# First attention as a slot pipeline: the probabilities turned by VectorE blocks and a trip through DRAM

## What was changed

The first attention is written anew as a pipeline of slots. In slot t each engine does its part for several tiles at once: the scores, row maximum and exponentials of tile t+1, the turn of tile t, the copy and split of tile t-6 and the weighing of tile t-7. Projections of q, k and v and the outputs are spread over the slots and share two PSUM banks as a ring.

The eight transposes on TensorE are gone. ScalarE writes the exponentials in a permuted order, VectorE transposes all 32 x 32 blocks of a tile in one instruction, one transfer stores the 512 KB of the tile to DRAM, and four fetches, each to 32 partitions, bring it back turned. ScalarE then copies the high part and GpSimd subtracts for the low part (VectorE does so for two tiles at the end). The weights of the next pass are loaded and split by parts inside the slots, some copies of it on ScalarE. The bias of the output is put into the sum by transfers.

```diff
-            def turn(half, i):
-                pe.wait_ge(exp_done, half * tiles + i + 3)
-                for half_tile in range(2):
-                    use = turn_use(i, half_tile)
-                    take_ring(half, use)
-                    for j in range(GT):
-                        kt = half_tile * GT + j
-                        mm = nc.tensor.transpose(ring(use)[:, j * P:(j + 1) * P], prob[:, i % 2, kt * P:(kt + 1) * P], k.ident[:])
-                    mm.then_inc(ring_full, 1)
...
+    SQ = 32
+    NSQ = P // SQ
+    STORES, SLOTS = 4, 8
+    WEIGH_AT, KEEP_AT, OUT_AT = 7, 11, (13, 15)
+    TAIL = GROUPS * GT - GT + OUT_AT[1] + 1
...
+        spill = nc.dram_tensor(f"{name}_spill", (SLOTS, P, SEQ), F32, kind="Internal").ap()
...
+            def store(m, tile):
+                group = m * GROUPS + tile // GT
+                if tile % GT == 0:
+                    wait(sp, fetched[tile // GT % 2], m, 16 * NSQ * TILES // 2, 16 * NSQ * GT * (tile // GT // 2))
+                sp.wait_ge(turned, group * GT + (tile % GT + 1))
+                sp.dma_start(spill[tile % SLOTS], turned_prob[:, tile % 2, :]).then_inc(stored[tile % STORES], 16)
+
+            def fetch(m, tile):
+                group = m * GROUPS + tile // GT
+                if tile % GT == 0:
+                    wait(sp, weighed, group - 1, GT, 0)
+                sp.wait_ge(stored[tile % STORES], (group + 1) * 16)
+                for b in range(NSQ):
+                    to = probT_lo[b * SQ:(b + 1) * SQ, tile // GT % 2, :, tile % GT, :, :].bitcast(F32).rearrange("p a k n -> p a (k n)")
+                    sp.dma_start(to, spill[tile % SLOTS].rearrange("(a i) (b n) -> b i a n", a=NSQ, b=NSQ)[b]).then_inc(fetched[tile // GT % 2], 16)
+
+            def exchange(m):
+                for group in range(GROUPS):
+                    tiles = range(group * GT, (group + 1) * GT)
+                    for t in tiles[:3]:
+                        store(m, t)
+                    for t in tiles[:2]:
+                        fetch(m, t)
+                    store(m, tiles[3])
+                    for t in tiles[2:]:
+                        fetch(m, t)
...
+                    if not last(m) and group in LOAD_AFTER:
+                        next_weights(m, LOAD_AFTER[group])
...
+        def split_lo(engine, part, done):
+            hi, lo = part_pair(part)
+            engine.tensor_tensor(lo, f32(lo), f32(hi), ALU.subtract).then_inc(done, 1)
...
+            def turn_prob(m, tile):
+                wait(dve, exp_done, m, TILES, tile + 1)
+                wait(dve, stored[(tile - 2) % STORES], m, 16 * TILES // STORES, 16 * ((tile - 2) // STORES + 1))
+                nc.vector.transpose(turned_prob[:, tile % 2, :], prob[:, tile % 2, :]).then_inc(turned, 1)
...
+            def probT_take(m, part):
+                group, j = part // GT, part % GT
+                if j == 0:
+                    wait(act, fetched[group % 2], m, 16 * NSQ * TILES // 2, 16 * NSQ * GT * (group // 2 + 1))
+                wait(act, weighed, m, PARTS, part - GT + 1)
+                hi, lo = part_pair(part)
+                nc.scalar.activation(hi, f32(lo), ACT.Copy).then_inc(hi_done, 1)
...
+            def weigh(m, part):
+                group, j = part // GT, part % GT
...
+                out = o_bank(group).rearrange("p (t a n) -> p t a n", t=GT, a=NSQ)
+                for kt in (2 * j, 2 * j + 1):
+                    mm = three_passes(nc, out, [h[:, kt, head_cols(head)] for h in v], probT_part(part, kt),
+                                      start=kt == 0, stop=kt == ST - 1)
+                mm.then_inc(weighed, 1)
...
+            def slot(m, at):
+                if there(m, at + 1, TILES):
+                    score(m, at + 1)
...
+                for kind, unit in uses_of(m, at):
+                    (project_qk if kind == "qk" else project_v if kind == "v" else output)(m, unit)
+                if there(m, at - WEIGH_AT, PARTS):
+                    weigh(m, at - WEIGH_AT)
```

More of the change, by code:

```diff
@@ new lines, in attention0_stage, with there, wait, qk_unit @@
+    STATS_ACC, NORM_ACC, ADD_X, NORM_X = {25: 0, 28: 1}, {27: 0, 30: 1}, {31: 0, 33: 1}, {32: 0, 34: 1}
+    TURN_X, TAKE_X = {35: 0, 37: 1}, {36: 0, 38: 1}
+    SCALE_MLP, FIRST_HI = 34, 35
+    def there(m, i, per_pass):
+        return not isinstance(m, int) or 0 <= m * per_pass + i < passes * per_pass
+    def wait(eng, sem, m, per_pass, count):
+        value = m * per_pass + count
+        if not isinstance(value, int) or value > 0:
+            eng.wait_ge(sem, value)
+    def qk_unit(slot):
+        half, i = divmod(slot, half_tiles)
+        if i % 2:
+            return None
+        return 8 * half + 4 + i // 2 if i < ST else 8 * (half + 1) + (i - ST) // 2
@@ new lines, in v_unit, with out_unit @@
+    def v_unit(m, slot):
+        half, i = divmod(slot, half_tiles)
+        if isinstance(m, int) and m == 0 and half <= 0 and i not in (13, 15):
+            return V_FIRST.get(slot)
+        if isinstance(m, int) and m == 0 and half < 0 or i not in V_AT:
+            return None
+        return 4 * (half + V_AT[i][0]) + V_AT[i][1]
+    def out_unit(slot):
+        for part in range(2):
+            if (slot - OUT_AT[part]) % GT == 0:
+                return 2 * ((slot - OUT_AT[part]) // GT) + part
+        return None
@@ new lines, in uses_of, with slots_of @@
+    def uses_of(m, slot):
+        found = []
+        for kind, unit, per_pass in (("qk", qk_unit(slot), QK), ("out", out_unit(slot), OUTS), ("v", v_unit(m, slot), V)):
+            if unit is not None and there(m, unit, per_pass):
+                found.append((kind, unit))
+        return found
+    def slots_of(m):
+        return range(-1 if m == 0 else 0, TAIL if m == passes - 1 else TILES)
+    per_pass_of = dict(qk=QK, out=OUTS, v=V)
+    in_ring = [("qk", u) for u in range(4)]
+    place = {(0, *use): n for n, use in enumerate(in_ring)}
@@ new lines, in attention0_stage, with ring_place @@
+    for m in range(passes):
+        for slot in slots_of(m):
+            for kind, unit in uses_of(m, slot):
+                place[m, kind, unit] = len(in_ring)
+                in_ring.append((kind, m * per_pass_of[kind] + unit))
+    steady = [[place[m, kind, unit] % 2 for slot in slots_of(m) for kind, unit in uses_of(m, slot)] for m in range(1, passes - 1)]
+    assert all(one == steady[0] for one in steady)
+    def ring_place(m, kind, unit):
+        return place[m if isinstance(m, int) else 1, kind, unit]
@@ L443, in attention0_stage @@
+        probT_hi = st.sb("probT_hi", [P, GT, NSQ, GT, 2, SQ], F32R)
+        probT_lo = st.sb("probT_lo", [P, 2, NSQ, GT, ST, SQ], F32R)
         o = st.halves("o", [P, NB])
         neg_max = st.sb("neg_max", [P, 2])
[L445 to L448, removed]
@@ L467, in qk_chunk @@
[L467 to L486, removed]
+        total = st.sb("total", [P, half_tiles])
@@ new lines, in attention0_stage @@
+        fetched = [sem(f"fetched{n}") for n in range(2)]
+        hi_done, lo_done, lo_done_dve, weighed = (sem(n) for n in ("hi_done", "lo_done", "lo_done_dve", "weighed"))
+        o_hi_done, o_done, out_full, added, inverted = (
+            sem(n) for n in ("o_hi_done", "o_done", "out_full", "added", "inverted"))
+        first_scaled, first_hi = sem("first_scaled"), sem("first_hi")
+        block = ctx.enter_context(nc.Block())
+        scores = lambda tile: k.psum[:, tile % 2 * 2:tile % 2 * 2 + 2, :]
@@ new lines, in attention0_stage, with qk_part, probT_part @@
+        o_bank = lambda group: k.psum[:, 4 + group % 2, :]
+        turn_banks = lambda g: k.psum[:, 4:4 + KC, :]
+        last_turn_banks = lambda g: k.psum[:, g * KC:(g + 1) * KC, :]
+        def qk_part(m, unit):
+            half, head, u = unit // 8, unit // 4 % 2, unit % 4
+            which = u // 2 if isinstance(m, int) and m == 0 and unit < 4 else 1 - u // 2
+            return half % BATCH, head, which, u % 2
+        def probT_part(part, kt):
+            group, j = part // GT, part % GT
+            hi, lo = probT_hi[:, j, :, :, kt % 2, :], probT_lo[:, group % 2, :, :, kt, :]
+            return [a.rearrange("p a t n -> p t a n") for a in (hi, lo)]
@@ new lines, in each_slot, with v_split_at @@
+        def each_slot(eng, slot):
+            for at in slots_of(0):
+                slot(0, at)
+            with eng.Fori(1, passes - 1) as m:
+                for at in range(TILES):
+                    slot(m, at)
+            for at in slots_of(passes - 1):
+                slot(passes - 1, at)
+        last = lambda m: isinstance(m, int) and m == passes - 1
+        first = lambda m: isinstance(m, int) and m == 0
+        def v_split_at(m, at):
+            half, i = divmod(at, half_tiles)
+            table = SPLIT_V_FIRST if first(m) and half == 0 else SPLIT_V
+            if i not in table:
+                return None
+            head, p = table[i]
+            return 4 * half + 2 * head + p
@@ L514, in load_bias, with set_acc, next_weights @@
```

(180 more changed lines are left out.)

554 lines of the change are left out of this document (219 added, 335 removed).

## The program it belongs to

```python
w = codes * jnp.repeat(scales, block_size, axis=0)      # for q, k, v and o
q = _mxfp4_matmul(x, wq_codes, wq_scales) + bq          # k and v alike
scores = jnp.einsum('bqhd,bkhd->bhqk', q, k) / jnp.sqrt(jnp.float32(HEAD_DIM))
attn = jax.nn.softmax(scores, axis=-1)
out = jnp.einsum('bhqk,bkhd->bqhd', attn, v).reshape(B, S, NUM_HEADS * HEAD_DIM)
return _mxfp4_matmul(out, wo_codes, wo_scales) + bo
```

## Baseline

| what | value |
|---|---|
| time, median of 3 | 2234.36 us |
| span of the profiled execution | 2229.7 us |
| PE busy | 2113.1 us (95%) |
| DVE busy | 1468.3 us (66%) |
| ACT busy | 1186.4 us (53%) |
| POOL busy | 568.0 us (25%) |
| DMA moved | 41.03 MB, mean 18 GB/s |

### One profiled run, no edit

How to read it: one execution, slowest core, us unless ns; L and a number is a source line. 1 busy time by engine, 2 the same in 40 slices (tenths; PEclk the granted TensorE clock), 3 DMA queues, 4 the chain that set the end, 5 groups by cost and what they waited for, 6 DMA issues and landing times. The chain is left out here.

```text
span 2229.7 us, 35904 instructions
## 1 busy us (share of the span) xinstructions
PE 2113.1 (95%) x12680; PEld 1707.6 (77%) x12680; DVE 1468.3 (66%) x2625; ACT 1186.4 (53%) x2160; POOL 568.0 (25%) x559
## 2 busy tenths in 40 slices
PE   6999999999999999999999999989999989899996
PEld 5888888888888888888888877764555446788885
DVE  6676676676676676676676685447767773555555
ACT  5565565564465465465465465527666764333333
POOL 3021031031031031031031015412434444444443
PEclk9999999999999999999999999999999998899998
DMA  2010010020010010010020002000000010010001
GB/s 82 1 41 2 1 41 2 1 41 2 1 41 2 1 41 2 1 41 2 1 41 29 1 8 76 1 8 4 4 6 4 1 44 15 29 36 25 19 1 38
DMA packets 37688, 41.03 MB, mean 18 GB/s; under 512 B 7937, under 2 KB 33409, under 8 KB 37505
## 3 DMA queue, kind: packets, MB, share of 16 engines
q1 hardware_dynamic: 37504, 38.57, 6.5%
HBM read 36.45 MB, written 2.10 MB: 17 GB/s over the span
## 5 line engine op out<-in xcount | busy, mean ns | idle before, releaser
L825 ACT ACTIVATE attn_probT_hi<-psum 128x512 fp32r<-128x512 f32 x512 | 278.4, 595 | 304.1 <-PE psum L678 304.1
L890 DVE TENSOR_REDUCE attn_neg_max<-psum 128x1 f32<-128x1024 f32 x256 | 313.2, 1224 | 192.0 <-PE psum L81 191.3
L948 DVE TENSOR_TENSOR attn_probT_lo<-psum,attn_probT_hi 128x512 fp32r<-128x512 f32 x512 | 327.5, 681 | 28.1 <-ACT attn_probT_hi L825 28.0
L799 ACT ACTIVATE attn_prob<-psum,attn_neg_max 128x1024 f32<-128x1024 f32 x256 | 287.0, 1121 | 7.2 <-DVE attn_neg_max L890 7.2
L678 PEld LDWEIGHTS psum<-ident_sb,attn_prob 128*128 128x128 f32 x2048 | 237.2, 140 | 61.5 <-DVE attn_probT_lo L948 13.3
L678 PE MATMUL psum<-ident_sb,attn_prob 128*128 128x128 f32 x2048 | 266.7, 273 | 11.3 <-ACT attn_prob L799 11.3
L608 POOL TENSOR_TENSOR attn_v_lo<-x_sb,attn_v_hi 128x512 fp32r<-128x512 f32 x64 | 82.2, 1284 | 761.3 <-ACT attn_v_hi L833 761.3
L81 PE MATMUL psum<-attn_probT_hi,attn_v_hi 128*128 128x512 f32 x512 | 212.7, 416 | 0.6 <-DVE attn_probT_lo L948 0.6
L81 PE MATMUL psum<-attn_key_hi,attn_q_lo 128*128 128x512 f32 x512 | 201.1, 393 | 9.3 <-issue 9.3
L81 PE MATMUL psum<-attn_key_hi,attn_q_hi 128*128 128x512 f32 x512 | 201.3, 393 | 4.9 <-DVE xT_lo L348 4.9
L81 PE MATMUL psum<-attn_probT_lo,attn_v_hi 128*128 128x512 f32 x512 | 201.7, 394 | 0.0
(11 more groups left out here) (237 smaller groups left out, 4813.4 us busy)
## 6 DMA issues: line engine op xcount, KB each, us to landing
attn_v_all<-in_moe_w SPq DMA_DIRECT2D x23, 384.0 KB, 3.0
acc_sb<-in_x SPq DMA_DIRECT2D x4, 512.0 KB, 6.0
x_sb<-in_wq_codes SPq DMA_DIRECT2D x8, 256.0 KB, 2.5
x_sb<-in_wq_scales SPq DMA_DIRECT2D x32, 64.0 KB, 3.0
x_sb<-in_wk_codes SPq DMA_DIRECT2D x8, 256.0 KB, 3.7
x_sb<-in_wk_scales SPq DMA_DIRECT2D x32, 64.0 KB, 4.5
x_sb<-in_wv_codes SPq DMA_DIRECT2D x8, 256.0 KB, 5.0
x_sb<-in_wv_scales SPq DMA_DIRECT2D x32, 64.0 KB, 5.6
```

Source lines behind the costliest of these rows:

```text
L799: nc.scalar.activation(prob[:, i % 2, :], scores(i).rearrange("p a b -> p (a b)"), ACT.Exp, bias=neg_max[:, i % 2:i % 2 + 1], accum_out=to ...
L825: nc.scalar.activation(probT[0][:, g % 2, half_tile * GT:(half_tile + 1) * GT, j * P:(j + 1) * P], ring(use).rearrange("p (t n) -> p t n", ...
L890: nc.vector.tensor_reduce(neg_max[:, i % 2:i % 2 + 1], scores(i), AX.XY, ALU.max, negate=True).then_inc(max_ready, 1)
L948: nc.vector.tensor_tensor(to[1], ring(use).rearrange("p (t n) -> p t n", n=P), f32(to[0]), ALU.subtract).then_inc(ring_free, 1)
```

## Timing with the edit

Run time went down by 4.6%.

The changed kernel takes 2128.89 us, the median of 4 runs (2126.4 to 2130.24), against 2231.5 us for the kernel before beside it. The ratio is 0.954, with a 95% interval of 0.9513 to 0.9566: 103 us less, where 151 us (2231.5 - 2080) had been forecast. The profiled execution's span is 2128.5 us.

What follows compares the result with a forecast made beforehand. TensorE bounded the first attention before; after, the DMA would, at 4.35 us a tile, 4.5 with gaps. 256 tiles times 0.66 us saves 169 us, a longer drain gives back about 15: 2080 us, range 1975 to 2230.

Steps and rivals of the forecast that it cites:

- TensorE had been the bound, and its turns lay on the path: First attention: TensorE, busy 171.7 of 174 us, bounds it; the eight turns of each tile lie on the path.
- their price: The eight turns of a tile on TensorE: 1.04 us a tile removed, leaving TensorE about 4.12 us.
- a trip that hides wholly: Case that the DMA to DRAM and back hides wholly in the first attention: kernel time 1980 us.
- The reading of the row: In the kernel before, the eight turns of a tile were read as 1.03 us of unbroken TensorE time.
- The other engines would fit: Per tile, VectorE's turn 1.3 us, GpSimd's subtraction about 2.6 us, ScalarE's copy equal to two evictions; each fits into 4.12 us.
- The DMA would set the pace at 4.35 us a tile: First attention: the DMA, not TensorE, sets the pace: 4.1 us for the round trip plus 0.27 us for weights.
- The sum: DMA cost of a tile's store and fetches: 1.05 MB at 257 GB/s takes 4.1 us; next weights add 0.27 us.
- Gaps would make it 4.5 us: Four fetches of a group, with three stores, must fall between the weighing freeing their buffer and the one needing them: 4.5 us a tile.
- counted as bytes: Loads of the next weights, about 2.2 MB in 32 tiles, add 0.27 us a tile to the DMA.
- The drain: End of the first attention: slots lagging by up to 15 behind the scores lengthen the drain, giving back about 15 us.
- The strongest way to the other side: Stores and fetches together move only 195 GB/s: 5.7 us a tile, kernel about 2380 us; slower had chance 0.18.

## Afterwards

### Why the prediction was right in direction and too large in size

**The main cause.** The kernel became faster because TensorE no longer turns the probabilities (some 0.85 us of 5.1 us a tile), and it gained only 103 us because the stores of the turned tiles were issued late: they stand in one sync queue behind the fetches of the last group and the loads of the next weights, and VectorE, with two buffers, waited 226 us for them. Moving the stores to a queue of their own, with the same bytes, took the kernel from 2128.9 to 2047.4 us and that wait to 38 us. A quarter of the bytes in the old order took it to 2035.7 us and the wait to 76 us, as short transfers in front of a store delay it less; both together gave 2026.9 us. So long transfers and their order make the delay together, and either edit takes most of it away.

**TensorE had been the bound, and its turns lay on the path: right, but their price was too large.** It had been busy 171.7 of 174 us. With the round trip made cheap (stores in their own queue and a quarter of the bytes) it is busy 750 of 750 us and the kernel takes 2026.9 us, 204 us under the kernel before. The prediction took 1.04 us a tile off, which left 4.12 us for TensorE and 1980 us for a trip that hides wholly. But a tile takes 4.24 us in that run, where the 255 steps of the kernel before took 5.09 us each: 0.85 us less. The reading of the row was at fault. In the kernel before the eight turns that start at 421.01 us last 1.03 us, but the next matmul starts at 421.80 us, after 0.79 us, and overlaps the end of the last turn:

```profile
421.80 0.36 PE L81 MATMUL psum<-attn_wo_hi,attn_o_hi 128*128 128x256 f32 x1
```

**The other engines would fit: right.** VectorE's turn was put at 1.3 us and takes 1.24, GpSimd's subtraction at 2.6 us and takes 2.40; ScalarE's copy of a tile takes 1.05 us.

**The DMA would set the pace at 4.35 us a tile: wrong.** The sum took 257 GB/s for both ways, from loads alone. With the stores in their own queue and every byte still moved, a tile takes 4.31 us, TensorE is busy 745.8 of 750 us, and the fetches wait 244 us for TensorE's weighing. The DMA share of 0.90 there is an estimated 3.9 us of transfers a tile (0.90 times 4.31). In that run the two queues can be told apart: the stores moved 134.23 MB in 17.3% of 16 engines' 2043 us, which is 380 GB/s for the time they took; the queue of the fetches and loads, 174.82 MB in 35.3%, 242 GB/s. The stores, in rows of 4 KB, were costed too dear; whether their rows or their direction makes them fast, no run separates. A quarter of the bytes brings that run only 20 us.

**Gaps would make it 4.5 us: the size was too small and the reason was another.** A tile takes 4.65 us from first to last. The prediction looked for the gap between the weighing that frees a buffer and the fetches that fill it, but the sync queue waited only 31 us for that weighing and ScalarE only 30 us for fetches. The term that was missing is the place of the weight loads: they were counted as bytes (0.27 us a tile), not as five to eight issues ahead of a store. Issuing the same loads one place later, behind the next group's first store, brings 58 us, to 2070.6 us. The remaining 23 us, up to the run with a queue for the stores, are put down to the fetches that still stood ahead of them; no run moves these alone.

**That 2080 us came within 49 us is in part luck.** The 4.35 us charged to the DMA lies near the 4.24 us that TensorE's own work takes, and so hid that the turns' price was too large; the gaps on top were 0.4 us a tile (4.65 - 4.24) and not 0.15 us.

The Trainium skill, "DMA: Bandwidth & Descriptors", in "Queues, rings and completion order", states that the sync engine and ScalarE each own a ring on each of the same 16 DMA engines, and that an engine goes round between the queues it has work for. By that rule, the trace agrees: issued by ScalarE, the stores show as a second queue, and VectorE's wait for them goes from 226 to 38 us although the share of the 16 engines is no lower (0.88 in the changed kernel and 0.90 then, from 300 to 1050 us). The same page says under "Anatomy of one DMA — SWDGE (gpsimd) path" that a semaphore wait is made by the issuing sequencer before dispatch. Here too the trace agrees: the sync engine of the changed kernel waited 107.5 us for stores that a fetch needs, and what stood behind waited with it.

**The drain: right, 18 us against 15.** Behind the last row maximum the stage took 38 us, where it had taken 20.

**The strongest way to the other side, a round trip at 195 GB/s or less: it didn't happen.** The DMA moved 243 GB/s in the middle of the stage. TensorE was no longer the bound either: with one of the three matmuls of each weighing left out, some 118 us of work, the kernel took only 17 us less, and TensorE was busy 668.8 of 750 us.

### What to carry to other kernels

When work is moved to a trip through DRAM, read the issuing queue's program like any engine's: what stands ahead of the transfer that frees a buffer, and how long does its issue take? Put loads that have time behind the transfer that has none, or give that transfer another queue, but count what the issues cost the engine that owns it. And a DMA share of 0.9 isn't proof that the DMA sets the pace: change the order with the same bytes first.

### What the runs showed of the hardware that had not been expected

Early in the stage of the changed kernel, eight loads of the output bias and five of the k weights, all but one of them broadcast to partitions, stand ahead of a store, and all compute engines stop for it. Stretches of that time (PE, PEld, DVE, ACT and POOL busy us, granted clock, DMA share, GB/s):

```profile
80.00:85.00 5.00, 2.30 (x9) 1.22 (x7) 0.00 (x0) 0.00 (x0) 2.79 (x2) 1.00 0.77 72
85.00:90.00 5.00, 0.00 (x0) 0.00 (x0) 0.00 (x0) 0.00 (x0) 0.00 (x0) 0.71 0.63 68
90.00:96.00 6.00, 0.00 (x0) 0.00 (x0) 0.00 (x0) 0.00 (x0) 0.00 (x0) 0.50 0.80 266
96.00:100.00 4.00, 0.30 (x1) 0.30 (x2) 3.33 (x4) 1.56 (x3) 0.00 (x0) 0.50 0.51 167
```

With those loads in flight the DMA engines are busy for 0.63 to 0.77 of the time but move only 68 to 72 GB/s; with the stores that follow they move 266. The loads of the bias look like the slow ones: the scales of the k weights, issued behind them in 6.95 us, took 1.82 us to issue in the next pass, where no bias load stood ahead (start, us, what). No run leaves the bias loads out.

```profile
82.46 6.95 SPq L621 DMA_DIRECT2D x_sb<-in_wk_scales  x4
...
238.20 1.82 SPq L621 DMA_DIRECT2D x_sb<-in_wk_scales  x4
```

TensorE, which has nothing to do, falls from a granted clock of 1.00 to 0.50 (1.2 GHz) while it is idle, and is still there from 96 to 100 us, as its work begins again.
